# A float32 tile transposed by a DMA as two planes of 16-bit halves, in place of TensorE's transposition

## The edit

For tiles 6 to 63, ScalarE copies the normalised tile, seen as 16-bit integers, into two planes (low halves and high halves) in `row16`; a DMA transposes both planes into `fin16`; and ScalarE copies them back, interleaved, over `xa`, now transposed. The shares read `xa` in place of `ps_t`. `row16` is the memory of `hxl` and `fin16` that of `fin`, so VectorE waits for the transposition before it writes `hxl`, and for the join before it writes `fin`. Tiles 0 to 5 are transposed by TensorE as before.

```diff
 CS_ROOT = float(np.float32(np.sqrt(0.19 * 2 ** 22)))
 FIRST, LOOPED = 2, 7
+PLANES = 6
 def rwkv_swiglu_kernel(nc, x, time_decay, time_first, share_k, share_v, share_r, wk, wv, wr, wo, bo,
                        w_gate, w_up, w_down, c, wmod, out, mod_dram):
     nc.disable_value_cache = True
-    F32, F16, BF16 = mybir.dt.float32, mybir.dt.float16, mybir.dt.bfloat16
+    F32, F16, BF16, U16 = mybir.dt.float32, mybir.dt.float16, mybir.dt.bfloat16, mybir.dt.uint16
     ALU = mybir.AluOpType
     ACT = mybir.ActivationFunctionType
     AX = mybir.AxisListType
...
         x2 = sb("x2", [P, 4, H], F32)
         st2 = sb("st2", [P, 16], F32)
         hx = sb("hx", [P, H], F32)
-        hxl = sb("hxl", [P, 2, H], F16)
+        row16 = sb("row16", [P, 2, H], U16)
+        hxl = row16[:, :, :].bitcast(F16)
         xT = sb("xT", [P, 2, KC, P], F16)
         tq = sb("tq", [P, HALF], F32)
-        fin = sb("fin", [P, H], F32)
+        fin16 = sb("fin16", [P, 2 * H], U16)
+        fin = fin16[:, :].bitcast(F32)
+        planes = row16[:, :, :]
+        planes_T = fin16[:, :].rearrange("p (a n) -> p a n", a=2)
         sq = sb("sq", [P, HALF], BF16)
         sqx = sb("sqx", [P, H], BF16)
         nq = sb("nq", [P, HALF], F16)
...
         gb_in = sem("gb_in")
         stored = [sem(f"stored{n}") for n in range(4)]
         ln1_v, ln1_p, ln1_s, ln1_t = (sem(n) for n in ("ln1_v", "ln1_p", "ln1_s", "ln1_t"))
+        split_s, split_in = sem("split_s"), sem("split_in")
         hT_s = sem("hT_s")
         mix_v = sem("mix_v")
         kinh_s, kinl_p = sem("kinh_s"), sem("kinl_p")
...
         dn_t, fin_v, fin_p = sem("dn_t"), sem("fin_v"), sem("fin_p")
-        PER = {ln1_v: 2, ln1_p: 3, ln1_s: 1, ln1_t: 1, hT_s: 25, mix_v: 1, kinh_s: 3, kinl_p: 3,
+        PER = {ln1_v: 2, ln1_p: 3, ln1_s: 1, ln1_t: 1, split_s: 1, split_in: 16, hT_s: 25, mix_v: 1, kinh_s: 3, kinl_p: 3,
                kvr_t: 3, exp_s: 2, cin_p: 2, cout_p: 2, wkv_v: 12, rwh_s: 1, rwl_p: 1,
                o_t: 1, o_v: 4, o_p: 3, o_s: 1, aff_p: 2, bias_p: 1, xq_v: 8, xq_s: 1, xq_p: 3, xt_in: 16,
                gu_t: 4, sg_s: 4, h2_v: 4, hq_v: 16, hq_s: 2, hq_p: 6, ht_in[0]: 32, ht_in[1]: 32, dn_t: 1, fin_v: 1, fin_p: 1}
...
         def ln1_load(sp, n):
             if past(later(n, -2)):
-                sp.wait_ge(ln1_t, nth(sp, ln1_t, later(n, -2)))
+                if by_planes(later(n, -2)):
+                    sp.wait_ge(hT_s, nth(sp, hT_s, later(n, -2)))
+                else:
+                    sp.wait_ge(ln1_t, nth(sp, ln1_t, later(n, -2)))
             sp.dma_start(xa[:, n[1] % 2, :], tile_of(xt, n)).then_inc(xa_in[n[1] % 2], 16)
         def ln1_stats(dve, n):
...
             act.wait_ge(ln1_p, nth(act, ln1_p, n))
             nc.scalar.activation(xa[:, n[1] % 2, :], xa[:, n[1] % 2, :], ACT.Identity, scale=st1[:, 9:10],
                                  bias=st1[:, 11:12]).then_inc(ln1_s, 1)
+        def by_planes(n):
+            return not isinstance(n[0], int) or n[1] >= PLANES
+        def plane(n):
+            return later(n, -PLANES)
+        def halves(v):
+            return v.bitcast(U16).rearrange("p (n a) -> p a n", a=2)
+        def ln1_split(act, n):
+            act.wait_ge(ln1_s, nth(act, ln1_s, n))
+            act.wait_ge(xt_in, nth(act, xt_in, later(n, -6)))
+            nc.scalar.copy(planes, halves(xa[:, n[1] % 2, :])).then_inc(split_s, 1)
+        def ln1_planes(sp, n):
+            sp.wait_ge(split_s, nth(sp, split_s, plane(n)))
+            sp.dma_start_transpose(planes_T.rearrange("p a (k n) -> p (a k) n", n=P),
+                                   planes.rearrange("p a n -> p (a n)")).then_inc(split_in, 16)
+        def ln1_join(act, n):
+            act.wait_ge(split_in, nth(act, split_in, plane(n)))
+            nc.scalar.copy(halves(xa[:, n[1] % 2, :]), planes_T).then_inc(ln1_t, 1)
+        def tile_T(n):
+            return xa[:, n[1] % 2, :] if by_planes(n) else ps_t[:, :]
         def ln1_transpose(pe, n):
             pe.wait_ge(ln1_s, nth(pe, ln1_s, n))
...
             seq = n[0] + n[1] // SEQ
             act.wait_ge(ln1_t, nth(act, ln1_t, n))
             for k in range(KC):
-                nc.scalar.activation(dst[:, m, k, :], ps_t[:, k * P:(k + 1) * P], ACT.Identity,
+                nc.scalar.activation(dst[:, m, k, :], tile_T(n)[:, k * P:(k + 1) * P], ACT.Identity,
                                      scale=table[:, m, 0, k, at_seq(seq)], bias=table[:, m, 1, k, at_seq(seq)]
                                      ).then_inc(hT_s, 1)
...
                     if runs(o):
                         sp.wait_ge(fin_p, nth(sp, fin_p, o))
                         sp.dma_start(tile_of(ot, o), x2[:, o[1] % 4, :]).then_inc(stored[o[1] % 4], 16)
+                    if runs(q) and by_planes(q):
+                        ln1_planes(sp, q)
                     transposes(1, 5, IC)
                     if runs(n) and not ends(g):
                         if runs(g):
...
                         if ends(g):
                             silu(g, 2)
                         silu(g, 3)
+                        if runs(q) and by_planes(q):
+                            ln1_split(act, q)
                         square_half(g, 1)
                     if j < -1:
...
                             act.wait_ge(wkv_v, nth(act, wkv_v, later(p4, -1)))
                         act.wait_ge(kvr_t, nth(act, kvr_t, p4, 1))
                         nc.scalar.activation(ek[:, :, :], both(ps_k), ACT.Exp, scale=1.0 / (SX * SW)).then_inc(exp_s, 1)
+                    if runs(q) and by_planes(q):
+                        ln1_join(act, q)
                     if j < -1:
                         for m in range(3):
                             ln1_now(act, q, m)
...
                         qx(6)
                         if past(later(n, -1)):
                             dve.wait_ge(xt_in, nth(dve, xt_in, later(n, -1)))
+                        if runs(q) and by_planes(q):
+                            dve.wait_ge(split_in, nth(dve, split_in, plane(q)))
                         qx(7)
                         qx(8)
...
                         if past(later(o, -1)):
                             dve.wait_ge(fin_p, nth(dve, fin_p, later(o, -1)))
                         dve.wait_ge(gb_in, (t + (o[1] // SEQ + 1)) * 16)
+                        if runs(n5) and by_planes(n5):
+                            dve.wait_ge(ln1_t, nth(dve, ln1_t, n5))
                         nc.vector.scalar_tensor_tensor(fin[:, :], ps_o[:, :], 1.0 / (SQ * SW), tab[:, 4, :],
                                                    ALU.mult, ALU.mult).then_inc(fin_v, 1)
...
                         modulation_ends(dve)
                     if runs(g):
                         gated(g, 1)
-                        if runs(n5):
+                        if runs(n5) and not by_planes(n5):
                             dve.wait_ge(hT_s, nth(dve, hT_s, n5))
                         dve.wait_ge(h2_v, nth(dve, h2_v, g, 2))
...
                         finish(o)
                     if runs(n):
                         dve.wait_ge(aff_p, nth(dve, aff_p, n))
-                        if runs(n5):
+                        if runs(n5) and not by_planes(n5):
                             dve.wait_ge(hT_s, nth(dve, hT_s, n5))
                         for k in range(1, 5):
                             qx(k)
...
                                                 [[w_pr[:, m, a, k, ch:ch + P] for a in range(2)] for k in range(KC)],
                                                 [[pair[:, m, a, k] for a in range(2)] for k in range(KC)])
                             last.then_inc(kvr_t, 1)
-                    if runs(q) and j >= -1:
+                    if runs(q) and j >= -1 and not by_planes(q):
                         transpose_tile()
                     if fills(g):
                         r = j + 5
```

## The program it belongs to

```python
mod = (silu(c) @ wmod).reshape(8, 6, 1, 512)           # sa, ca, ga, sb, cb, gb
ga, gb = sign(g) * max(abs(g), 0.25)
h = layernorm(x) * (1 + ca) + sa
shifted = h moved down by one row of the sequence
k, v, r = (h * mix + shifted * (1 - mix)) @ W.T        # three mixes and weights; r = sigmoid(r)
num, den = scan over the 1024 rows of td * carry + exp(k) * v, td * carry + exp(k)
x = x + ga * ((r * wkv) @ Wo.T + bo)
h = layernorm(x) * (1 + cb) + sb
x = x + gb * fp4_linear(silu(fp4_linear(h, w_gate)) * fp4_linear(h, w_up), w_down)
# fp4_linear rounds both operands to the FP4 grid, in blocks of 16
```

## Baseline

| | |
|---|---|
| median of 3 runs | 2257.21 us (2256.62 to 2258.28) |
| profiled execution, its own time | 2257.55 us |
| its span in the trace | 2255.7 us |
| mean granted TensorE clock | 0.977 |
| PE busy | 2143.6 us, 95% |
| DVE (VectorE) busy | 2078.7 us, 92% |
| ACT (ScalarE) busy | 1335.4 us, 59% |
| POOL (GpSimd) busy | 1256.5 us, 56% |
| DMA queue q1, share of 16 engines | 25.7% |

### One profiled run, no edit

The page is one execution under the profiler, slowest core; times in us unless marked ns, Lnnn a source line. Parts: engine busy times, 40 slices in busy tenths (PEclk is TensorE's granted clock), DMA queues, the critical chain, the costliest instruction groups (busy, mean ns, idle before and its releaser), DMA issues.

```text
span 2255.7 us, 51037 instructions
## 1 busy us (share of the span) xinstructions
PE 2143.6 (95%) x14272; PEld 1398.7 (62%) x14272; DVE 2078.7 (92%) x3238; ACT 1335.4 (59%) x2800; POOL 1256.5 (56%) x1805
## 2 busy tenths in 40 slices
PE   5548999999999999999999999999999999999997
PEld 2235666666666666666666666666666666666654
DVE  8889999999999999999999999999999999999885
ACT  5866665666566656665666566566656665666311
POOL 5535555655665566555555655565556556655431
PEclk8669999999999999999999999999999999999999
DMA  7311222222222222321232222322322222222222
GB/s 245 101 52 30 54 64 56 71 59 66 50 71 63 65 48 53 80 69 45 53 83 64 50 53 64 82 49 55 64 56 71 58 66 50 71 63 60 45 57 47
DMA packets 302456, 146.89 MB, mean 65 GB/s; under 512 B 266928, under 2 KB 266928, under 8 KB 301112
## 3 DMA queue, kind: packets, MB, share of 16 engines
q1 hardware_dynamic: 295200, 143.01, 25.7%
q10 hardware_dynamic: 6944, 0.29, 0.2%
HBM read 63.47 MB, written 16.86 MB: 36 GB/s over the span
## 4 chain that ended last, share of the span: by engine, by line
PE 82%; DVE 9%; issue 4%; POOL 1%; ACT 1%; DMA 1%; DVEq 0%; SPq 0%; POOLq 0%
PE bank L1288 56%; PE bank L1407 18%; PE bank L1304 6%; PE bank L281 1%; DVE amax L362 1%; DVE tq L370 1%; POOL h2l L570 1%; PE bank L752 1%; DMA h2T<-h2l 1%; DVE h L1232 0%; DVE nq L372 0%; DVE bank L366 0%; DVE h2l L377 0%; DMA tab<-in_L_ffn_w_up_dram 0%; ACT bank L382 0%
## 5 line engine op out<-in xcount | busy, mean ns | idle before, releaser
L1288 PE MATMUL bank<-w_gu,xT 128*128 128x352 f16 x5952 | 901.0, 313 | 10.6 <-DMA xT<-hxl 7.7
L1288 PEld LDWEIGHTS bank<-w_gu,xT 128*128 128x128 f16 x5952 | 582.5, 98 | 327.9 <-DMA xT<-hxl 7.9
L1288 PE MATMUL bank<-mixed,w_pr 128*128 128x256 f16 x4608 | 516.0, 273 | 0.0
L1288 PEld LDWEIGHTS bank<-mixed,w_pr 128*128 128x128 f16 x4608 | 452.3, 98 | 66.4
L1407 PE MATMUL bank<-w_dn,h2T 128*128 128x512 f16 x2112 | 469.2, 380 | 6.3 <-DMA h2T<-h2l 6.0
L1407 PEld LDWEIGHTS bank<-w_dn,h2T 128*128 128x128 f16 x2112 | 206.4, 98 | 244.8 <-DMA h2T<-h2l 10.1
L304 ACT ACTIVATE before<-bank,a_before 128x128 f32<-128x128 f32 x768 | 275.1, 481 | 19.0 <-ACT before L297 12.8
L978 ACT ACTIVATE sg<-bank 128x352 f32<-128x352 f32 x256 | 118.1, 462 | 275.7 <-PE bank L1288 274.8
L432 POOL TENSOR_SCALAR st<-st 128x1 f32<-128x1 f32 x128 | 120.8, 944 | 286.6 <-DVE st L428 283.1
L304 ACT ACTIVATE mixed<-bank,a_now 128x128 f32<-128x128 f32 x768 | 278.6, 552 | 0.0
L382 ACT ACTIVATE sq<-h 128x704 bf16<-128x704 f32 x128 | 100.8, 787 | 295.5 <-DVE h L368 295.4
(11 more groups left out here) (117 smaller groups left out, 3126.0 us busy)
## 6 DMA issues: line engine op xcount, KB each, us to landing
xa<-in_L_attn_x_dram SPq DMA_DIRECT2D x64, 256.0 KB, 2.7
x<-in_L_attn_x_dram SPq DMA_DIRECT2D x64, 256.0 KB, 2.8
out_dram<-x SPq DMA_DIRECT2D x64, 256.0 KB, 2.0
tab<-mod_dram SPq DMA_DIRECT2D x8, 1024.0 KB, 4.7
w_dn<-in_L_wmod_dram SPq DMA_DIRECT2D x4, 1024.0 KB, 7.4
h2T<-h2l SPq DMA_TRANSPOSE x256, 2.8
tab<-in_L_ffn_w_gate_dram SPq DMA_DIRECT2D x11, 256.0 KB, 3.4
tab<-in_L_ffn_w_up_dram SPq DMA_DIRECT2D x11, 256.0 KB, 4.0
```

The lines of the kernel that those rows point to most:

```text
L1288: last = nc.tensor.matmul(out, left[k][a], right[k][b], start=(k == 0 and i == 0), stop=(k == n - 1 and i == 2))
```

## On the chip

The kernel now needs 1.3% more time.

| | before | after |
|---|---|---|
| median | 2256.91 us (4 runs) | 2286.89 us (4 runs, 2285.7 to 2288.77) |
| profiled execution, its own time | 2257.55 us | 2285.7 us |
| its span in the trace | 2255.7 us | 2283.9 us |
| ratio, 95% interval | | 1.0129 [1.0117, 1.0142] |

The change makes the kernel slower by 1.3%, 30 us. The forecast was 2243 us, and 2286.89 lies outside its range.

The account below looks back on a forecast made before the run. TensorE's 25.5 us saving was to be cut to 16 us by VectorE becoming the bound, less a little for imperfect coupling: 14 us, giving 2243 us, range 2233 to 2256.

Parts of the forecast that it names:

- TensorE holds the chain and the transpositions cost it 0.44 us a step: Mid-run, TensorE has hardly a gap at 32.33 us a step; removing four transpositions from 58 steps would give 25.5 us.
- VectorE becomes the bound, at 31.85 us a step and 257.5 us a turn of eight: VectorE's own pace plus 2.71 us at the loop's back edge: eight steps take 2.2 us less than now.
- the 16 us: Gain left of TensorE's 25.5 us once VectorE is the bound: 58 / 8 x 2.2 us.
- The join lies in that wait: ScalarE waited 1.79 us ahead of tanh, even late after the back edge; the added join copy, about 1.2 us, fits there.
- The new waits on VectorE cost nothing: VectorE's added waits are for events several microseconds old.
- The sentence on the slower kernel: Late transposition or doubled strided copies delay tanh, affine passes and next silu: 0.5 us a step, 2286 us; slower, chance 0.10.

## Afterwards

### Why the prediction was wrong

The forecast was 2243 us (2233 to 2256), 14 us faster than before; measured were 2286.9, 30 us slower.

**Main cause.** The 30 us are a wait on ScalarE, not work. The transposed planes land in the memory of `fin`. So their DMA is issued behind GpSimd's last read of `fin` and the store that follows it, 4.8 us after the split is done (median), and ScalarE's join waits for the landing (81.0 us in 57 waits). Behind the join, in ScalarE's program order, stand tanh, the 24 shares (its scale-and-bias reads of the tile), a table load and the first silu of the next step, on which VectorE waits. With the same split, DMA and join, but the join reading untransposed data that was ready, the kernel took 2256.7 us; with the planes landing in `th` (the output of tanh) and their DMA issued right behind the split, and the kernel computing the same, 2252.2 us (below: the early kernel); as the change was made, 2286.9 us. With both copies but no DMA it took 2253.8 us, so the copies' own time is not the cause.

**How the delay reaches VectorE.** In the six turns of the loop behind its first back edge (48 steps) the change takes 29.9 us more than the early kernel. VectorE waits 12.6 us longer for silus. Its sum `mixed` takes 7.3 us more: ScalarE's late casts make GpSimd's product `rw` late, and the sum takes 2.05 us in place of 1.76 where the two overlap by 0.4 us, which they do in 42 of 64 tiles in place of 7. Its product `th` takes 2.9 us more, beside GpSimd's late `hx`, in one step of most turns. The other 7 us are smaller gaps that were not followed up. That overlap with GpSimd lengthens these two is read from the traces; no run moved GpSimd's work alone.

**TensorE holds the chain and the transpositions cost it 0.44 us a step: right for the kernel before.** The products now stand directly behind each other. TensorE's busy time fell by 13 us in the change, and by 20.5 us (0.35 us a step) where the DMA is early.

**VectorE becomes the bound, at 31.85 us a step and 257.5 us a turn of eight: right as a floor, too large as a gain.** When the planes are transposed early, one turn (the fins from 1051.13 to 1308.87) takes 257.7 us. But five turns average 258.1, against 259.4 before: a gain of 1.3 us a turn, not the 2.2 worked out from one turn of the kernel before. The early kernel has three single steps of 32.3 to 32.7 us in the first two of these turns, and in each of them `mixed` takes 2.04 us or more; where nothing is transposed, steps of 32.2 to 32.5 us come in every turn (258.65 us a turn). Why they come just there was not found. A part of the gain is given back at the end: at the fin of the step behind the loop's last turn the early kernel leads by 7.9 us (2079.68 against 2087.56), at the last fin by 5.6 (2245.55 against 2251.15). There TensorE's weight loads wait for the DMA of the rounded row: before 2.54 and 2.09 us, now 2.52, 1.07 and 3.64. So the 16 us were a gain of about 4 to 6 us, as the kernel without any transposition (2254.3 us) shows.

**"The join lies in that wait": the step that failed.** I had taken the 1.79 us that ScalarE waited ahead of tanh as room for a join of 1.2 us, without working out when its input lands. The copies were sized well (1.04 and 1.34 us against 1.2) and so was the landing (3.1 us at the median against 3). But the start was not: in a regular step GpSimd's sum, the store and then the DMA put the issue 15.8 us behind fin, the landing 18.8 and the end of the join 20.2. Before, tanh began 19.0 to 19.7 us behind fin in the two steps after a back edge. That join ends 0.5 to 1.2 us after tanh was to begin, where I had put no delay.

**The new waits on VectorE cost nothing: right.** VectorE was idle 15.8 us at the back edges ahead of `fin`, against 15.5 before, and nowhere else in the loop ahead of it.

**The shares were not costed at all.** They read `xa` in SBUF in place of the PSUM bank, and twelve take 4.72 us in place of 4.29 (`before`) and 4.71 in place of 4.35 (`now`), 0.8 us a step on the same path. With the late join and these longer shares the regular step went from 31.85 to 32.2 us, and most of that 0.35 is the 0.29 us of the longer sum `mixed`. What the 0.8 us cost by themselves was not measured; the kernel without any transposition has them too, and there VectorE waits only 0.4 us for silus in the 48 steps. The Trainium skill, "Perfetto Trace Analysis", section "Optimizing Scalar/DVE Operations", puts ScalarE's access overhead at about 93 ns on SBUF and 51 ns on PSUM. The trace agrees in size: each share takes 36 ns more (`before`) or 30 ns more (`now`).

**Late landings.** The DMA of the planes took 3.1 us at the median, but in one step in six of the seven turns the join began only 5.1 to 5.6 us behind the issue. In one such turn, the step of the landing and the next took 33.58 and 34.26 us, 4.1 us over twice 31.85. That is most of the loss, since the early kernel's 258.1 us a turn is 4.9 us less than the change's 263.0. With the join not waiting, landings of 4.9 us came in the same steps and cost nothing (2256.7 us).

**The other side.** The sentence on the slower kernel named this mechanism (a late landing, so a late tanh, late shares and a late silu for VectorE) and 2286 us; measured were 2286.9. Its price of 0.5 us a step is about what came out (30 us over 58 steps), though mostly in a few steps of each turn and only in part through the silu, so the close number is partly luck. The chance of 0.10 that I gave it was too low: the issue time of the DMA could have been read off the store's row before.

### What to carry to other kernels

Where a DMA is put between two instructions of one engine, work out when it can start (what frees its destination, what stands ahead of it on its queue), add its landing, and compare that with when the engine comes to the wait; idle time ahead of the next instruction is no room if the input arrives at the end of it. Memory shared with another tile is an ordering too, as is the place on the queue: a destination that was free earlier, with the issue ahead of the store, turned 2286.9 us into 2252.2 us with the same work. An engine that is late can also cost a full one by moving a third engine's work beside it: compare the means of the same instruction before and after, and not only the waits. And where two engines are nearly full, work out the gain of unloading the first from the second's pace over several turns, not one.

### What the runs showed of the hardware

- ScalarE's copy of 128x1024 16-bit elements took 1.04 us reading with a stride of two and writing densely, and 1.34 us reading densely and writing with a stride of two.
- VectorE's sum `mixed` (128x1536, float32) took 1.75 to 1.79 us where GpSimd's product `rw` ended less than 0.2 us after the sum had begun, and 2.04 to 2.06 us where it ended 0.4 to 0.5 us after (the kernel before and the change). VectorE's `th` (128x512, float32) took 0.63 us, and 0.98 to 1.39 us in the six steps of the change where GpSimd's `hx` ran into it.
- The same DMA transposition from the same place in the program landed in 3.0 to 5.5 us. In the step of the 5.5 us the store ahead of it needed 4.3 us (2.4 in a regular step), and two instruction transfers fall into the same 7 us. A slow store is not needed for it: with the join not waiting, the landing in that step took 4.9 us behind a store of 2.3 us. Whether the instruction transfers hold it up was not tried. Issued early, ahead of the store, all 58 landed in 3.2 to 3.7 us.

The store ahead of the late transposition, from the DMA view of 1207 to 1214 us (KB each, us to landing):

```profile
q8 instruction: 1, 0.02, 0.9%
q14 instruction: 1, 0.01, 0.3%
...
out_dram<-x SPq DMA_DIRECT2D x1, 256.0 KB, 4.3
h2T<-h2l SPq DMA_TRANSPOSE x2, 3.2
fin<-row SPq DMA_TRANSPOSE x1, 5.5
```
